# Filler rows of a routed feed-forward: one tile per expert written behind the final counts, in place of four tiles written ahead of them

## The chip, the cores and the metric

The kernel runs on one core of a Trainium2 chip. The metric is device time in microseconds (us), from the launch of the program to its end, as the median of several runs. A core has five engines that run their own instruction streams and meet only through semaphores: TensorE (PE; weight loads are listed as PEld), VectorE (DVE), ScalarE (ACT), GpSimd (POOL) and SyncE (SP), which here only issues transfers. Transfers are carried by 16 DMA engines.

## The reference

One transformer block over 32 batches of 256 tokens with 128 features. First comes a differential attention with 16 heads, behind an adaptive layer norm. Then comes a feed-forward with eight experts, of which each token uses two:

```
logits = einsum('bth,eh->bte', x, router_w) + router_b
topv, topi = top_k(logits, 2);  gates = softmax(topv)
for e in range(8):
    w = sum(gates * (topi == e), -1)
    h = silu(x @ gate_w[e].T) * (x @ up_w[e].T)
    acc = acc + (h @ down_w[e].T) * w
x = x + gb * acc
```

Which tokens go to which expert is known only from the data.

## The kernel before, in words

**The attention part** is a pipeline over batches. In iteration i every engine works on parts of batches i+3 to i-3, in 16 steps that the code numbers s = 0 to 15. The loop is unrolled for i from -4 to 34, so that each engine has one fixed instruction stream. The last stage of a batch, three iterations behind (`bR`), is the routing: VectorE picks the two experts of each token, ranks the tokens within their expert and adds the batch's counts to `carry`; its result `idx` says in which row of the DRAM tensor `rows_sorted` each token goes. GpSimd then scatters the batch's 512 rows there with four indirect transfers (L1650). Each expert has a region of its own in `rows_sorted`, which grows from its start.

**The feed-forward part** works on 71 tiles of 256 sorted rows (`FT`). For a tile SP loads the rows (L483 reads the tile's row number from a table, L484 issues the transfer), PE transposes them (L548), ScalarE and VectorE bring the expert's weights in two parts (`w_now`, L609 and L737), PE does the gate, up and down products (L535, L571), ScalarE applies the silu (L621) and the gates (L632), and GpSimd scatters the results to `pair_out` (L807). Six row buffers take turns: a load into one waits until the results of the tile six before it are stored (`pairs_stored`).

**The handover.** The first 12 tiles are drawn up early, from the counts after 28 of the 32 batches (`make_early_tables`, on VectorE in iteration 31, step 2). They contain full tiles only. Eight of them are worked on inside the last three iterations (32 to 34), in between the remaining attention and routing work, at steps listed in `EARLY_STEPS_OF`. The table of the other 59 tiles needs the final counts and is made by `make_tables` on VectorE in iteration 34, step 12; right behind it in VectorE's stream stands the work of tile 8.

**The fillers.** An expert's last tile is rarely full. So that its spare rows are not taken for tokens, `rows_sorted` must hold filler rows behind each expert's last token; their pair number lies out of bounds, and the scatter to `pair_out` drops them. Before the change VectorE copies `carry` to the integer tensor `endi` after batch 28, that is in iteration 31 (L1597), and SP, at the start of iteration 32, reads the eight numbers and issues for each expert one transfer of `AHEAD` = 8 blocks of 128 filler rows behind that count (L865 to L870): 1024 rows, of which the last three batches then overwrite what they need. GpSimd's scatter of batch 29 waits for these fills (L1648).

SP's stream in iterations 31 to 34 is, in order: rows of tiles 0 to 2; the fills; the modulation rows `mods` of batch 31 (L916); rows of tiles 3 to 5; rows of tiles 6 to 8; and behind the loop (`ffn_sp`) rows of tiles 9 to 11, the wait for the tables, the fills and all scatters (L509 to L512), and the rows of tile 12 onward.

Of the kernel before, what the change touches and what calls it, by code (L numbers as in the profile page):

```python
# [10 lines left out]
ALU = mybir.AluOpType  # L11
ACT = mybir.ActivationFunctionType
AX = mybir.AxisListType

P = 128
NB, SEQ, DIM = 32, 256, 128
# [23 lines left out]
FT = 2 * P  # L40
# [7 lines left out]

FFN_TILES = ROUTED // FT + NE - 1
LAST_PADS = FFN_TILES - ROUTED // FT  # L50
LATE = 3
AHEAD = (LATE * SEQ + FT) // P
FILLS = NE + 1
SORTED_ROWS = NE * REGION + LAST_PADS * FT
RW = DIM + 2
# [57 lines left out]
def adaln_block(nc, x, w_qk, w_v, w_o, lambdas, rms_col, router_w, router_b, gate_w, up_w, down_w,  # L113
                c_t, w_mod, max_ones, ident, mask_q, before, iota, ramp, pair_no, tile_no, filler, out):
    ctx = ExitStack()
    with ctx:  # L116
# [356 lines left out]
                for c in range(FIN_RING):  # L473
                    body(Tile(reg, c, FIN_RING))

        EARLY_STEPS = 21
        TABLE_STEPS = 19

        def load_rows(sp, j):
            if not (j.static and j.c < RING):  # L480
# [24 lines left out]
        def ffn_sp(sp):  # L505

            for c in range(3 * RING // 2, EARLY):
                load_rows(sp, Tile(None, c))
            sp.wait_ge(tables, TABLE_STEPS)  # L509
            sp.wait_ge(filled, 16 * FILLS)  # L510
            for i in range(2):
                sp.wait_ge(scattered[i].sem, scattered[i].per * NB // 2)  # L512

            def body(j):
                if t_active(j.plus(2)) and not (j.static and j.c + 2 < EARLY):
                    load_rows(sp, j.plus(2))

            tiles(sp, body)
            for r in range(RING):
                sp.wait_ge(pairs_stored[r], 32 * len(range(r, FFN_TILES, RING)))  # L520

            def final(g):
                if not g.static:

                    sp.wait_ge(fin_done, (g.n - FIN_RING) + 1)
                sp.dma_start(fin_in[:, g.slot, :].rearrange("p (b k) -> p b k", b=GROUP),
                             pair_out[bass.ds(g.n * GROUP * 2 * SEQ, GROUP * 2 * SEQ), :]
                             .rearrange("(b p r) c -> p b (r c)", b=GROUP, p=P)).then_inc(fin_loaded[g.slot], 16)

            groups(sp, final)  # L530
# [132 lines left out]
        def make_early_tables(dve):  # L663
# [3 lines left out]
            def step(ins):  # L667
                count[0] += 1
                ins.then_inc(early_tables, 1)
                dve.wait_ge(early_tables, count[0])  # L670
# [21 lines left out]
            step(V.tensor_tensor(used[:, 0:NE], used[:, 0:NE], ends[:], ALU.min))  # L692
            step(V.tensor_scalar(first_used[:], used[:, 0:1], float(FT), None, ALU.mult))
            step(V.tensor_scalar(base_row[:], tileno[:], float(FT), first_used[:], ALU.mult, ALU.add))
            assert count[0] == EARLY_STEPS, count

        def make_tables(dve):
# [15 lines left out]
            step(V.tensor_tensor(first[:], ends[:], used[:, 0:NE], ALU.subtract))  # L713

            step(V.tensor_scalar(jump[:], jump[:], float(FT), float(REGION), ALU.mult, ALU.add))
            for e in range(1, NE):
                step(V.tensor_tensor(first[:, e:e + 1], first[:, e:e + 1], first[:, e - 1:e], ALU.add))

            left = FFN_TILES - EARLY
            ge = table_view[:, 0:left * NE].rearrange("p (j e) -> p j e", e=NE)  # L720
# [114 lines left out]
        def _(sp):  # L835
# [26 lines left out]
                                 max_ones[3 * t:3 * t + SHIFTS]).then_inc(more_loaded, 16)  # L862

            def body(i):
                if i.c == NB:  # L865
                    sp.wait_ge(tables, 1)
                    for e in range(NE):
                        start = sp.value_load(endi[0:1, e:e + 1], min_val=0, max_val=NE * REGION - AHEAD * P)
                        sp.dma_start(rows_sorted[bass.ds(start, AHEAD * P), :].rearrange("(m p) r -> p m r", p=P),
                                     fill[:].unsqueeze(1).to_broadcast([P, AHEAD, RW])).then_inc(filled, 16)  # L870
                b = i.plus(4)
                if active(b) and b.n:

# [438 lines left out]
        def _(dve):  # L1312
# [171 lines left out]
            def body(i):  # L1484
# [7 lines left out]
                for s in range(NH):  # L1492
# [90 lines left out]
                    if s == 12:  # L1583
                        hrow = h2[:, bR.par].rearrange("p j t r -> p (j t) r")
                        if active(bR):

                            wait(dve, route, bR, 9)
                            V.reciprocal(hrow[:, 0:NT, DIM + 1], gden[:]).then_inc(route.sem, 1)
                            V.tensor_scalar(hrow[:, :, DIM].bitcast(I32), hrow[:, :, DIM].bitcast(I32), float(4 * SEQ), None, ALU.add)
                            wait(dve, route, bR, 10)  # L1590
                            V.reduce_sum(posf[:], posm[:], AX.X).then_inc(route.sem, 1)
                            wait(dve, route, bR, 12)
                            V.tensor_tensor(hrow[:, NT:2 * NT, DIM + 1], hrow[:, 0:NT, DIM + 1], gexp[:], ALU.mult).then_inc(route.sem, 1)
                            wait(dve, route, bR, 13)
                            V.tensor_copy(idx[:, bR.par, :], posf[:]).then_inc(route.sem, 1)
                            if bR.c == NB - LATE - 1:
                                V.tensor_copy(endi[:], carry[:]).then_inc(tables, 1)  # L1597
                    if s == 13 and active(b2):
                        normalise(b2, 0, 0, 0, 0)
# [19 lines left out]
        def _(pool):  # L1619
# [23 lines left out]
            def scatter(b, k):  # L1643
                if k == 0:
                    wait(pool, route, b, ROUTE_ROWS)
                    wait(pool, h2_copied, b)
                    if b.c == NB - LATE:
                        pool.wait_ge(filled, 16 * FILLS)  # L1648
                    settle(pool)
                G.indirect_dma_start(rows_sorted, bass.IndirectOffsetOnAxis(idx[:, b.par, k:k + 1].bitcast(U32), 0),  # L1650
                                     h2[:, b.par, k // NT, k % NT, :], None).then_inc(scattered[b.par].sem, 16)
# [103 lines left out]
```

## Time and profile before

| what | value |
|---|---|
| median of 3 runs | 1422.78 us (1418.82 to 1422.97) |
| profiled execution, whole | 1421.28 us |
| its span, first to last instruction | 1419.5 us |
| mean granted TensorE clock | 0.977 of full |
| busy share of the span | PE 93%, DVE 78%, ACT 69%, POOL 60% |

PE is busy nearly throughout. In the profile's 40 slices of 35.5 us each its busy share is nine tenths or more, but for the first and the last few slices and for two in the middle:

```
PE   2899999999999999999999999997698999999984
```

The two slices that read 7 and 6 cover about 958 to 1029 us. That is the handover from attention to feed-forward: iteration 31 ends near 995 us, iterations 32 to 34 follow, and from about 1071 us on only the feed-forward tiles run. Idle time of an engine is given with what released it; a row of the form "PE ... [8.16 <-DMA ...]" says that PE stood idle for 8.16 us before this instruction, until that transfer landed.

### The profile page before, as it was taken

The numbers are of one execution on the slowest core, as the hardware profiler recorded it, in microseconds if no ns is written. First come the engines' busy times: TensorE is split into PE (matmuls) and PEld (weight loads), VectorE is DVE, ScalarE is ACT, GpSimd is POOL, SyncE is SP. The second block draws the span as 40 slices with busy tenths as digits, with TensorE's granted clock in tenths as the row PEclk, the third lists the DMA queues.
The fourth block names the chain that finished last, engine by engine and source line by source line (L and its number), as shares of the span: only waits on it lengthen the run. The fifth ranks groups of instructions, "written<-read, shape, count | busy, mean of one in ns | idle before, by whom it ended". The sixth has DMA issues, their size and how long they took to land. (4 is left out here: it accounts for less than half of the span.)

```text
span 1419.5 us, 41284 instructions
## 1 busy us (share of the span) xinstructions
PE 1317.1 (93%) x13806; PEld 1067.1 (75%) x13807; DVE 1106.8 (78%) x2847; ACT 974.3 (69%) x2042; POOL 848.5 (60%) x1254
## 2 busy tenths in 40 slices
PE   2899999999999999999999999997698999999984
PEld 1577777777777777777777777775688999999973
DVE  5878788888888888888888888887577666666647
ACT  2477777787787877878778787776574555556540
POOL 3255677677676776767767677665374344344346
PEclk9999999999999999999999999999899999999995
DMA  5445445454454644444444444331922121121119
GB/s 139 119 108 142 124 130 141 125 148 132 129 144 124 152 109 118 121 112 126 109 116 119 117 121 111 102 88 39 147 56 55 51 54 51 50 55 52 52 42 340
DMA packets 168969, 155.14 MB, mean 109 GB/s; under 512 B 20387, under 2 KB 146217, under 8 KB 168788
## 3 DMA queue, kind: packets, MB, share of 16 engines
q1 hardware_dynamic: 148168, 124.53, 34.0%
q0 software_dynamic: 8640, 16.93, 3.9%
q10 hardware_dynamic: 11984, 11.42, 2.9%
q8 instruction: 98, 1.61, 0.5%
q14 instruction: 79, 0.65, 0.2%
HBM read 87.64 MB, written 66.07 MB: 108 GB/s over the span
## 5 line engine op out<-in xcount | busy, mean ns | idle before, releaser
L1186 ACT ACTIVATE probs<-p_exp 128x512 f32<-128x512 f32 x768 | 448.0, 603 | 134.4 <-PE p_exp L1006 117.5
L1640 POOL TENSOR_SCALAR_AFFINE_SELECT probs<-probs 128x256 f32<-128x256 f32 (+1 forms) x768 | 366.8, 486 | 278.1 <-ACT probs L1186 264.8
L1395 DVE TENSOR_REDUCE mx<-p_max 128x2 f32<-128x512 f32 x512 | 351.0, 687 | 135.9 <-PE p_max L980 134.8
L807 POOL DMA_INDIRECT pair_out<-probs,v x142 | 142.3, 1002 | 204.4 <-ACT probs L632 176.4
L1029 PE MATMUL p_out<-probs,v 128*32 128x256 f32 (+1 forms) x4096 | 220.2, 332 | 11.0 <-POOL probs L1640 3.1
L978 PE MATMUL p_max<-kt,qt 96*128 96x256 bf16 x1024 | 197.7, 274 | 22.4 <-DVE probs L1373 11.3
L1006 PE MATMUL p_exp<-qt,kt 100*128 100x256 bf16 x1024 | 195.3, 272 | 0.0
L1029 PEld LDWEIGHTS p_out<-probs,v 128*32 128x32 f32 x4096 | 112.3, 109 | 81.6 <-POOL probs L1640 20.4
L1398 DVE TENSOR_REDUCE mx<-p_max 128x4 f32<-128x512 f32 x256 | 172.7, 675 | 0.6 <-PE p_max L989 0.5
L1650 POOL DMA_INDIRECT rows_sorted<-h,idx x128 | 134.9, 1054 | 35.8 <-issue 19.3
L621 ACT ACTIVATE ot<-p_exp 128x512 f32<-128x512 f32 x142 | 84.9, 598 | 93.1 <-PE p_exp L535 88.9
L980 PE MATMUL p_max<-mask,idb 128*128 128x256 bf16 x512 | 140.4, 274 | 0.0
L535 PE MATMUL p_exp<-rows_hi,w_now 128*128 128x256 f32 x568 | 137.7, 305 | 1.2 <-DVE w_now L737 1.2
L978 PEld LDWEIGHTS p_max<-kt,qt 96*128 96x128 bf16 x1024 | 88.0, 100 | 67.2 <-issue 20.6
L535 PE MATMUL p_max<-rows_hi,w_now 128*128 128x256 f32 x568 | 125.6, 284 | 0.0
L737 DVE TENSOR_TENSOR w_now<-w_all,w_now 128x1024 fp32r<-128x1024 f32 x71 | 87.4, 1231 | 30.7 <-ACT w_now L609 30.3
L1006 PEld LDWEIGHTS p_exp<-qt,kt 100*128 100x128 bf16 x1024 | 100.0, 98 | 14.0 <-issue 0.4
L1176 ACT ACTIVATE ot<-p_out,out_scale 128x256 f32<-128x256 f32 x256 | 106.8, 473 | 0.0
L986 PE MATMUL p_max<-kt,qt 96*128 96x128 bf16 x1024 | 100.1, 220 | 4.7 <-DVE mx L1395 3.7
L1012 PEld LDWEIGHTS p_exp<-qt,kt 100*128 100x128 bf16 x1024 | 79.2, 97 | 30.2
L535 PEld LDWEIGHTS p_exp<-rows_hi,w_now 128*128 128x128 f32 x568 | 99.0, 192 | 1.6 <-issue 1.5
L1012 PE MATMUL p_exp<-qt,kt 100*128 100x128 bf16 x1024 | 99.1, 218 | 0.0
(190 smaller groups left out, 2783.8 us busy)
## 6 DMA issues: line engine op xcount, KB each, us to landing
qt<-q_parts SPq DMA_DIRECT2D x64, 384.0 KB
q_parts<-part_h SPq DMA_DIRECT2D x96, 128.0 KB, 2.0
kt<-k_parts SPq DMA_DIRECT2D x128, 96.0 KB
v<-rows_sorted SPq DMA_DIRECT2D x71, 130.0 KB, 2.2
q_parts<-part_m SPq DMA_DIRECT2D x64, 128.0 KB, 2.0
kt<-k_parts SPq DMA_DIRECT2D x128, 64.0 KB
kt<-pair_out SPq DMA_DIRECT2D x16, 512.0 KB, 8.5
mods<-mod_rows SPq DMA_DIRECT2D x32, 192.0 KB
```

The source lines that it names most:

```text
L535: m = nc.tensor.matmul(to[:, f * FT:(f + 1) * FT], w_now[:, par, w, kind, (f0 + f) * P:(f0 + f + 1) * P], rows[:, par, :], start=(k == 0), ...
L807: nc.gpsimd.indirect_dma_start(pair_out, bass.IndirectOffsetOnAxis(rows_in[j.slot][:, t, DIM:DIM + 1].bitcast(U32), 0), rows_out[:, j.slot ...
L978: nc.tensor.matmul(p_max[:, bank, t * SEQ:(t + 1) * SEQ], qt[0:QK_ROWS, slot, h8, P:SEQ], kt[0:QK_ROWS, slot, t, h8, :], start=(t == 0), s ...
L980: m = nc.tensor.matmul(p_max[:, bank, :].rearrange("p (t k) -> p t k", t=2)[:, :, P:SEQ], idb[:], mask4[:, 0:2, :], start=False, stop=True)
L1006: m = nc.tensor.matmul(p_exp[:, bank, t * SEQ:(t + 1) * SEQ], kt[0:ALL_ROWS, slot, t, h8, 0:P], qt[0:ALL_ROWS, slot, h8, :], start=True, s ...
L1012: m = nc.tensor.matmul(p_exp[:, bank, c:c + P], kt[0:ALL_ROWS, slot, t, h8 - 1 + hh, P:SEQ], qt[0:ALL_ROWS, slot, h8 - 1 + hh, P:SEQ], sta ...
L1029: m = nc.tensor.matmul(p_out[32 * j:32 * j + 32, g % 2, SEQ - n:SEQ], v[:, b.par, tile, 2 * g + j // 2, :], src, start=(tile == 0), stop=( ...
L1186: nc.scalar.activation(probs[:, g % 2, k, :], p_exp[:, k, :], ACT.Exp, scale=SCALE).then_inc(exp_done.sem, 1)
L1395: m = V.reduce_max(mx[:, w, 1, :, h8:h8 + 1].rearrange("p t o -> p (t o)"), p_max[:, bank, :].rearrange("p (t k) -> p t k", t=2), AX.X, ne ...
L1398: m = V.reduce_max(mx[:, w, 0, :, h8 - 1:h8 + 1], p_max[:, bank, :].rearrange("p (t h k) -> p t h k", t=2, h=2), AX.X, negate=True)
L1640: G.affine_select(out=blocks, in_=blocks, compare_op=ALU.is_ge, fill=zero, base=0, pattern=[[0, 2 if k < 2 else 4], [1, P]], channel_multi ...
L1650: G.indirect_dma_start(rows_sorted, bass.IndirectOffsetOnAxis(idx[:, b.par, k:k + 1].bitcast(U32), 0), h2[:, b.par, k // NT, k % NT, :], N ...
```

## The change

Three things change.

- **Where the fills stand and how large they are.** `AHEAD` becomes 2 blocks (256 rows, one tile). `endi` is copied after the last batch, in iteration 34. The eight fills move in SP's stream from the start of iteration 32 to `ffn_sp`, behind the rows of tile 11 and ahead of those of tile 12. GpSimd's wait for them ahead of the scatter of batch 29 goes.
- **The running sum over experts in `make_tables`** was seven dependent additions on single columns. It becomes a product with a triangular 8 x 8 matrix and one sum over the free axis.
- **That matrix** (1 where the column's expert number is at most the row's) is made by one more step at the end of `make_early_tables`, in a part of `early_ge` that is free by then.

The transfers that SP issues, around the old place of the fills, before (`endi` the counts, `mods` the modulation rows, `tile_row` the table of row numbers):

```order
L484 DMA v<-rows_sorted 128x2x130
L868 TENSOR_LOAD endi [waits tables]
L868 ISA x2
L869 ISA
L869 DMA rows_sorted<-fill 128x8x130
...
L916 DMA mods<-mod_rows 128x384 [waits h2_step]
L483 TENSOR_LOAD tile_row [waits pv_done]
L483 ISA x2
L484 ISA
L484 DMA v<-rows_sorted 128x2x130
```

The same place after:

```order
L483 DMA v<-rows_sorted 128x2x130
L917 DMA mods<-mod_rows 128x384 [waits h2_step]
L482 TENSOR_LOAD tile_row [waits pv_done]
L482 ISA x2
L483 ISA
L483 DMA v<-rows_sorted 128x2x130
```

Between the rows of tile 2 and those of tile 3 the eight fills and their wait for `tables` are gone. Their new place in SP's stream, after the change, between the rows of tile 11 and those of tile 12:

```order
L483 DMA v<-rows_sorted 128x2x130
L510 TENSOR_LOAD endi [waits tables]
L510 ISA x2
L511 ISA
L511 DMA rows_sorted<-fill 128x2x130
...
L482 TENSOR_LOAD tile_row [waits scattered1,scattered0,pairs_stored0,filled,tables]
L482 ISA x2
L483 ISA
L483 DMA v<-rows_sorted 128x2x130
```

The load of tile 12 already waited for `filled` and `tables` before; now the fills are issued right in front of it. VectorE's stream at `make_tables`, before:

```order
L1595 CAST idx<-posf 128x4 [waits route]
L708 TENSOR_TENSOR ends<-carry,posm_ramp 128x8 [waits route]
...
L715 TENSOR_SCALAR jump<-jump 128x8 [waits tables]
L717 TENSOR_TENSOR first<-first 128x1 [waits tables] x7
L723 TENSOR_TENSOR kt<-tileno,first 128x472 [waits exp_ps,tables]
```

and after:

```order
L1596 CAST idx<-posf 128x4 [waits route]
L1598 CAST endi<-carry 128x8
L714 TENSOR_TENSOR ends<-carry,posm_ramp 128x8 [waits route]
...
L721 TENSOR_SCALAR jump<-jump 128x8 [waits tables]
L722 TENSOR_TENSOR early_ge<-early_ge,first 128x64 [waits tables]
L724 TENSOR_REDUCE first<-early_ge 128x8 [waits tables]
L730 TENSOR_TENSOR kt<-tileno,first 128x472 [waits exp_ps,tables]
```

The copy to `endi` has come in ahead of the chain, and two steps stand where seven stood. The diff:

```diff
--- before.py
+++ after.py
@@ -48,8 +48,7 @@
 
 FFN_TILES = ROUTED // FT + NE - 1
 LAST_PADS = FFN_TILES - ROUTED // FT
-LATE = 3
-AHEAD = (LATE * SEQ + FT) // P
+AHEAD = FT // P
 FILLS = NE + 1
 SORTED_ROWS = NE * REGION + LAST_PADS * FT
 RW = DIM + 2
@@ -473,8 +472,8 @@
                 for c in range(FIN_RING):
                     body(Tile(reg, c, FIN_RING))
 
-        EARLY_STEPS = 21
-        TABLE_STEPS = 19
+        EARLY_STEPS = 22
+        TABLE_STEPS = 14
 
         def load_rows(sp, j):
             if not (j.static and j.c < RING):
@@ -506,6 +505,11 @@
 
             for c in range(3 * RING // 2, EARLY):
                 load_rows(sp, Tile(None, c))
+            sp.wait_ge(tables, 1)
+            for e in range(NE):
+                start = sp.value_load(endi[0:1, e:e + 1], min_val=0, max_val=NE * REGION - AHEAD * P)
+                sp.dma_start(rows_sorted[bass.ds(start, AHEAD * P), :].rearrange("(m p) r -> p m r", p=P),
+                             fill[:].unsqueeze(1).to_broadcast([P, AHEAD, RW])).then_inc(filled, 16)
             sp.wait_ge(tables, TABLE_STEPS)
             sp.wait_ge(filled, 16 * FILLS)
             for i in range(2):
@@ -692,6 +696,8 @@
             step(V.tensor_tensor(used[:, 0:NE], used[:, 0:NE], ends[:], ALU.min))
             step(V.tensor_scalar(first_used[:], used[:, 0:1], float(FT), None, ALU.mult))
             step(V.tensor_scalar(base_row[:], tileno[:], float(FT), first_used[:], ALU.mult, ALU.add))
+            step(V.tensor_tensor(early_ge[:, 0:NE, :], tileno[:, 0:NE].unsqueeze(2).to_broadcast([P, NE, NE]),
+                                 tileno[:, 0:NE].unsqueeze(1).to_broadcast([P, NE, NE]), ALU.is_ge))
             assert count[0] == EARLY_STEPS, count
 
         def make_tables(dve):
@@ -713,8 +719,9 @@
             step(V.tensor_tensor(first[:], ends[:], used[:, 0:NE], ALU.subtract))
 
             step(V.tensor_scalar(jump[:], jump[:], float(FT), float(REGION), ALU.mult, ALU.add))
-            for e in range(1, NE):
-                step(V.tensor_tensor(first[:, e:e + 1], first[:, e:e + 1], first[:, e - 1:e], ALU.add))
+            step(V.tensor_tensor(early_ge[:, 0:NE, :], early_ge[:, 0:NE, :],
+                                 first[:].unsqueeze(1).to_broadcast([P, NE, NE]), ALU.mult))
+            step(V.reduce_sum(first[:], early_ge[:, 0:NE, :], AX.X))
 
             left = FFN_TILES - EARLY
             ge = table_view[:, 0:left * NE].rearrange("p (j e) -> p j e", e=NE)
@@ -862,12 +869,6 @@
                                  max_ones[3 * t:3 * t + SHIFTS]).then_inc(more_loaded, 16)
 
             def body(i):
-                if i.c == NB:
-                    sp.wait_ge(tables, 1)
-                    for e in range(NE):
-                        start = sp.value_load(endi[0:1, e:e + 1], min_val=0, max_val=NE * REGION - AHEAD * P)
-                        sp.dma_start(rows_sorted[bass.ds(start, AHEAD * P), :].rearrange("(m p) r -> p m r", p=P),
-                                     fill[:].unsqueeze(1).to_broadcast([P, AHEAD, RW])).then_inc(filled, 16)
                 b = i.plus(4)
                 if active(b) and b.n:
 
@@ -1593,7 +1594,7 @@
                             V.tensor_tensor(hrow[:, NT:2 * NT, DIM + 1], hrow[:, 0:NT, DIM + 1], gexp[:], ALU.mult).then_inc(route.sem, 1)
                             wait(dve, route, bR, 13)
                             V.tensor_copy(idx[:, bR.par, :], posf[:]).then_inc(route.sem, 1)
-                            if bR.c == NB - LATE - 1:
+                            if bR.c == NB - 1:
                                 V.tensor_copy(endi[:], carry[:]).then_inc(tables, 1)
                     if s == 13 and active(b2):
                         normalise(b2, 0, 0, 0, 0)
@@ -1644,8 +1645,6 @@
                 if k == 0:
                     wait(pool, route, b, ROUTE_ROWS)
                     wait(pool, h2_copied, b)
-                    if b.c == NB - LATE:
-                        pool.wait_ge(filled, 16 * FILLS)
                     settle(pool)
                 G.indirect_dma_start(rows_sorted, bass.IndirectOffsetOnAxis(idx[:, b.par, k:k + 1].bitcast(U32), 0),
                                      h2[:, b.par, k // NT, k % NT, :], None).then_inc(scattered[b.par].sem, 16)
```

## Rows read from the trace of the kernel before

**Rows 1.** Busy time of each engine by stretch; the last three: granted clock, DMA share, rate.

```profile
core 0: us, PE busy (x) PEld busy (x) DVE busy (x) ACT busy (x) POOL busy (x), PEclk, DMA share, GB/s
...
1012.00:1021.00 9.00, 0.84 (x8) 0.64 (x7) 2.32 (x15) 1.23 (x2) 3.53 (x4) 0.76 1.10 169
1021.00:1028.00 7.00, 7.00 (x40) 6.91 (x41) 4.41 (x17) 4.14 (x9) 0.00 (x0) 0.58 0.09 21
...
1110.00:1350.00 240.00, 240.00 (x2082) 240.00 (x2081) 166.44 (x248) 141.81 (x249) 97.73 (x99) 1.00 0.19 52
```

**Rows 2.** Who waited for whom, PE, 985 to 1075 us: total us, times, longest.

```profile
PE p_exp L548 <- DMA v<-rows_sorted: 8.2, 1, 8.2
```

**Rows 3.** SP's transfers in order of time: start us, us, line, out<-in, count.

```profile
983.28 2.73 SPq L484 DMA_DIRECT2D v<-rows_sorted  x3
991.96 15.90 SPq L869 DMA_DIRECT2D rows_sorted<-fill  x8
1007.91 3.18 SPq L916 DMA_DIRECT2D mods<-mod_rows  x1
1011.85 3.03 SPq L484 DMA_DIRECT2D v<-rows_sorted  x3
```

**Rows 4.** Transfers, 985 to 1075 us: count, KB each, median us to landing.

```profile
rows_sorted<-fill SPq DMA_DIRECT2D x8, 520.0 KB, 10.2
```

**Rows 5.** All row loads at L484: us from issue to landing.

```profile
DMA to landing us min/median/max: 2.1/2.2/9.0
```

**Rows 6.** POOL in order of time at 997 us.

```profile
997.47 0.68 POOL L1681 TENSOR_TENSOR h<-h,mods 128x256 f32<-128x256 f32 x1
```

**Rows 7.** PE in order of time around the long wait.

```profile
1012.48 0.28 PE L535 MATMUL p_max<-rows_hi,w_now 128*128 128x256 f32 x1
1020.92 0.69 PE L548 MATMUL p_exp<-idf,v 128*128 128x128 f32 x2 [8.16 <-DMA v<-rows_sorted]
...
1031.63 0.63 PE L1092 MATMUL p_mix<-idf,on_tok 128*128 128x128 f32 x4 [1.09 <-DVE on_tok L1502]
```

**Rows 8.** VectorE in order of time, 1012 to 1032 us.

```profile
1014.49 0.17 DVE L1564 TENSOR_TENSOR both<-chosen 128x16 bf16<-128x16 f32 x1
1021.65 0.42 DVE L749 CAST rows_hi<-p_exp 128x256 fp32r<-128x256 f32 x1 [6.99 <-PE p_exp L548]
...
1024.27 0.69 DVE L760 TENSOR_TENSOR kt<-ot,p_max 128x512 f32<-128x512 f32 x1 [1.74 <-PE p_max L535]
...
1030.80 0.68 DVE L1502 TENSOR_TENSOR on_tok<-o,rstd 128x512 f32<-128x512 f32 x1
```

**Rows 9.** VectorE in order of time at make_tables.

```profile
1062.02 0.17 DVE L1595 CAST idx<-posf 128x4 int32<-128x4 f32 x1
1062.22 0.17 DVE L708 TENSOR_TENSOR ends<-carry,posm_ramp 128x8 f32<-128x8 f32 x1
...
1063.71 1.32 DVE L717 TENSOR_TENSOR first<-first 128x1 f32<-128x1 f32 x7
1065.07 0.65 DVE L723 TENSOR_TENSOR kt<-tileno,first 128x472 f32<-128x472 f32 x1
```

**Rows 10.** PE in order of time behind make_tables and at tile 12.

```profile
1069.17 0.66 PE L548 MATMUL p_exp<-idf,v 128*128 128x128 f32 x2 [4.12 <-DVE rows_lo L751]
...
1087.11 0.38 PE L548 MATMUL p_exp<-idf,v 128*128 128x128 f32 x2
```

**Rows 11.** VectorE at the early tables.

```profile
975.16 0.25 DVE L682 TENSOR_TENSOR early_ge<-tileno,first 128x96 f32<-128x96 f32 x1
...
977.38 0.26 DVE L694 TENSOR_SCALAR base_row<-tileno,first_used 128x71 f32<-128x71 f32 x1
```

**Rows 12.** PE waiting behind the early tables.

```profile
978.24 0.27 PE L1055 MATMUL p_mix<-idb,nm 128*32 128x128 bf16 x2 [3.96 <-DVE xtmp L1512]
```

**Rows 13.** The copy to endi: duration ns min/median/max, first and last start.

```profile
L1597 DVE CAST endi<-carry x1: 383/383/383, 990.8 to 990.8; 128x8 int32<-128x8 f32 x1
```

**Rows 14.** SP loading the rows of tiles 11 and 12.

```profile
1061.14 10.81 SPq L484 DMA_DIRECT2D v<-rows_sorted  x2
```

## The prediction

> **What bounds the kernel now.** I read the busy shares by slice first. PE is busy nearly throughout, so a change is worth what it does to PE's idle time; the only idle stretch away from the two ends is the handover. The table by stretch then shows where: between 1012 and 1021 us PE works 0.84 of 9.00 us while the DMA engines are full (share 1.10, 169 GB/s); from 1110 to 1350 us it works all 240 us [rows 1]. The list of waits gives the reason, one wait of 8.2 us for the rows of a tile [rows 2]. The transfers that SP issues show which rows: SP spends 991.96 to 1007.86 us on the eight fills, then 3.18 us on the modulation rows, and issues the rows of tile 3 only at 1011.85 us [rows 3]. The fills carry 8 x 520 KB and land 10.2 us after issue at the median [rows 4]. A row load usually lands in 2.2 us, and once in 9.0 [rows 5]: 1011.85 + 9.0 = 1020.85, and at 1020.92 PE starts to transpose tile 3 [rows 7]. So tile 3 is late twice through the fills, by a late issue and by a slow landing.
>
> **The change part by part.** All sums are in the profiled execution's own time, 1421.28 us with a span of 1419.5 us.
>
> *The fills leave the start of iteration 32.* SP's next transfer, the modulation rows, then waits only for GpSimd's second step on batch 29's rows, which ends at 997.47 + 0.68 = 998.15 us [rows 6]. Three row loads took 2.73 us to issue, with 0.4 us for the last one's own instruction, so one follows the other in about 1.2 us [rows 3]; tile 3's transfer is issued near 999.7 us. It lands near 1002 us with the usual 2.2 us and near 1009 us with the worst 9.0 [rows 5]. PE is ready for it at 1012.76 us, the end of its last product before the wait [rows 7]. Both are early enough, so this wait of 8.16 us goes as a whole; the bound on what a queue could still do to tile 3 does not reach PE.
>
> What is late next? While PE stood, VectorE went on with routing work up to 1014.49 + 0.17 = 1014.66 us, and only then stood idle, 6.99 us, for PE's transposed rows [rows 8]. In the new kernel these rows are there by about 1013.3 us, so VectorE runs from 1014.66 us on: it gains 6.99 us. Its next step but one waited another 1.74 us for PE's products [rows 8]. PE did those after the wait at a granted clock of 0.58 on average over 1021 to 1028 us [rows 1], that is mostly at the lower of its two levels, 1.2 GHz. If PE starts them at 1012.8 us at the upper level, they are done before VectorE's two conversions (0.42 us each, 1014.7 to 1015.6 us), and this wait goes too. VectorE's chain then leads to its normalised rows at 1030.80 us, and PE waits for these (1.09 us, at 1031.63 us) [rows 7, 8]. So the whole handover behind comes earlier by VectorE's 6.99 + 1.74 = 8.73 us. PE alone would gain 8.16 us and the low clock's cost, about 7.00 x (1 - 0.58) = 2.9 us, in all 11.1 us [rows 1, 7]. The lower end is 8.16 us less any new low-clock stretch. I take 8.7, VectorE's, because its row shows PE waiting for it already in the old kernel.
>
> *`make_tables`.* Seven additions take 1.32 us and the next step begins 1065.07 - 1063.71 = 1.36 us after the first [rows 9]. In their place stand a product and a sum over 64 elements. The nearest row is the early tables' step on 96 elements, 0.25 us [rows 11]; with 0.03 us between dependent steps that makes 2 x 0.25 = 0.50 to 0.56 us, so 0.8 us are saved. The copy to `endi` now stands ahead of the chain. It took 0.38 us once [rows 13], while its neighbour of half the size takes 0.17 and the next step follows 0.20 us after that [rows 9]; between 0 and 0.4 us, I take 0.2. Net gain 0.6 us. It counts, since behind `make_tables` PE stands idle for 4.12 us until VectorE's rows of tile 8 are ready [rows 10]. Both bounds together: 0.3 to 0.9 us.
>
> *The early tables' extra step.* 64 elements, so at most 0.25 us as above, and 0.03 us between steps [rows 11]. It is on the path: the scaled output that follows it on VectorE is what PE waits 3.96 us for [rows 12]. Cost 0.25 us; the bounds are 0.15 and 0.5, since a write by a busy neighbour could stretch it.
>
> *The fills' new place.* They now stand in front of tile 12's rows, and behind them are queued on SP all later row loads. `endi` is ready about 1062.5 us on the old time axis (0.2 us behind the step at 1062.22 [rows 9]); SP is free then, tile 11 having been issued at 1061.14 us [rows 14]. A fill of 256 rows has the shape and size of a row load, the other way round, so I give it the row load's 1.2 us of issue: eight take 9.6 us, to 1072.5 us, and land by 1075 us with 2.2 us and by 1082 us with 9.0. Tile 12's rows then are issued at 1076 us instead of about 1071.6 us (the second of the two loads of 10.81 us [rows 14]) and land at 1078 us, with the slow figures at 1092 us. PE asks for them at 1087.11 us [rows 10]. By the usual figures 9 us remain, cost 0. By the slow ones it is 5 us late. I take the usual ones, since the eight transfers together move a quarter of the old bytes at 133 KB per 1.2 us, 111 GB/s, under the 169 GB/s that the engines moved when full [rows 1]. GpSimd's removed wait cost nothing before: the fills had landed by 1021 us.
>
> The sum: 8.7 + 0.6 - 0.25 = 9.05, so 1421.28 - 9.1 = 1412.2 us. The profiled execution was 1.5 us below the median of the three runs, 1422.78, and inside their spread; I keep 1412.2.
>
> A rule bears on the fills' price. A row load, 130 KB, lands in 2.2 us [rows 5]; a 520 KB fill among its seven fellows took 10.2 [rows 4]. The Trainium skill, "DMA: Bandwidth & Descriptors", section "Anatomy of one DMA", splits a transfer into a fixed 2.0 us, mostly the wait for the last byte's receipt, and bytes over 436 GB/s. By that a 130 KB fill costs an estimated 2.3 us and a 520 KB fill 3.2 us, so quartering the bytes would save little of each, and the old fills would not have held tile 3 for 9 us. For a single transfer the trace agrees; for the eight together it does not, so the sum goes by the trace; by the rule the new place costs 0 as well.
>
> **The rivals.**
>
> *A new low clock.* With the stall gone PE runs ahead of VectorE and stands instead about 1 to 2 us before the normalised rows. For it: PE's clock was low after each long wait [rows 1]. Against: only the 8.16 us wait is known to bring the low level in these rows, and at 1.09 us nothing is shown. A stretch like that of 1021 to 1028 us costs 2.9 us, so 1415.1 us. The Trainium skill, "TensorE: Matmul & The Clock Gate", section "The HAM clock gate", says that the throttled clock is the default and activity releases it, which speaks for this rival.
>
> *PE decides, not VectorE.* If VectorE's routing work is itself done sooner once the DMA engines are free, PE's 11.1 us come through: 11.1 + 0.6 - 0.25 = 11.45, so 1409.8 us. Against it, VectorE has in-order work up to 1014.66 us.
>
> *The gain is given back at tile 12.* The smaller fills land no better than worked at the slow end, tile 12's rows come 5 us late at 1092 us, and PE's clock falls again for 2.9 us: 1421.28 - 9.1 + 7.9 = 1420.1 us, no change.
>
> *Slower.* The same place, but issue and landing of a fill do not shrink with its bytes at all: the old set took 991.96 to about 1020.8 us, 28.8 us from first issue to the end of the jam [rows 3, 7]. From 1062.8 us that is 1091.6, tile 12's issue 1 us later and a landing of 9.0 us give 1101.6 us, 14.5 us after PE is ready; with the low clock 17.4 us are lost against 9.1 gained: 1429.6 us. It decides from the point where tile 12's rows land later than 1087.11 + 9.1 = 1096.2 us. Against it: full engines were what slowed the old set, and a quarter of the bytes does not fill them as long.
>
> **How the numbers follow.** The forecast has 0.58, the low clock 0.17, PE's full gain 0.08, the gain given back 0.12, slower 0.05. Measurement tells about 0.3%, 4.3 us, from no change; the bound against the median of before is 1418.5 us. The first three cases lie below it, which makes faster 0.83; the fourth makes same 0.12 and the fifth slower 0.05. The range for 8 in 10 goes from 1409 (PE's full gain and a little below) to 1418 us (the low clock and some part of the fourth case).
>
> **What would show it.** In the new profile the wait for row loads at tile 3 is absent and the stretch behind it runs at the full clock; SP issues the rows of tiles 3 to 5 right behind the modulation rows, some 12 us earlier than before; PE's wait for the normalised rows grows from 1.09 us to about 2. Tile 12's rows land well before PE asks for them, with the eight fills issued in under 10 us. The wait behind `make_tables` is some 0.6 us shorter, the one behind the early tables 0.25 us longer. Wrong would be a new wait of PE for row loads at tile 12 or later, or a low clock in iteration 33 that was not there.

## The result and the profile after

The changed kernel takes 1412.14 us (median of 5 runs, 1411.13 to 1412.85) against 1422.97 us (5 runs, 1418.82 to 1424.86) for the kernel before on the same chip: a ratio of 0.9927, 95% interval 0.991 to 0.9943, so it is 0.7% faster, and the interval lies clear of 1. On the chip of the second set of experiments the same pair gave 1411.36 and 1418.22 us, ratio 0.9951 (0.9934 to 0.9967). The profiled execution is the one of 1411.13 us, span 1409.3 us, mean granted clock 0.980.

First the table by stretch, which answers to [rows 1]; its last three columns are granted clock, DMA share and GB/s.

```profile
998.00:1004.00 6.00, 4.63 (x46) 4.31 (x38) 3.93 (x7) 4.08 (x6) 2.74 (x2) 1.00 0.39 85
1012.00:1021.00 9.00, 6.76 (x58) 6.29 (x57) 7.17 (x31) 7.72 (x15) 4.22 (x5) 1.00 0.13 37
1054.00:1062.00 8.00, 3.12 (x19) 2.73 (x18) 6.93 (x13) 1.14 (x4) 6.17 (x7) 0.78 0.56 161
1062.00:1067.00 5.00, 5.00 (x31) 5.00 (x31) 1.91 (x2) 2.33 (x5) 0.09 (x1) 0.66 0.28 66
1100.00:1340.00 240.00, 240.00 (x2082) 240.00 (x2081) 166.21 (x249) 141.93 (x249) 97.92 (x99) 1.00 0.20 52
```

In 1012 to 1021 us PE now works 6.76 of 9 us at full clock, with the DMA engines at a share of 0.13. The largest pause that is left in the handover lies at 1054 to 1067 us. SP's transfers in order of time, to be held against [rows 3, 14]:

```profile
999.76 0.35 SPq L917 DMA_DIRECT2D mods<-mod_rows  x1
1000.87 50.44 SPq L483 DMA_DIRECT2D v<-rows_sorted  x9
1052.81 8.86 SPq L511 DMA_DIRECT2D rows_sorted<-fill  x8
1065.13 31.33 SPq L483 DMA_DIRECT2D v<-rows_sorted  x8
```

and the landing times in us, of the row loads at L483, against [rows 5]:

```profile
DMA to landing us min/median/max: 2.1/2.2/3.8
```

and of the fills at L511, against [rows 4]:

```profile
DMA to landing us min/median/max: 2.3/3.3/4.1
```

Tile 3's rows are issued 11 us earlier, no row load takes over 3.8 us, and the eight fills go out in 8.9 us. PE's list of waits from 985 to 1075 us has no transfer near its head, in place of [rows 2]:

```profile
PE p_exp L552 <- DVE rows_lo L758: 4.7, 2, 3.3
PE p_out L1030 <- ACT ot L1177: 2.4, 3, 0.8
PE p_mix L1093 <- DVE on_tok L1503: 1.9, 1, 1.9
```

PE in order of time, rows picked out, which answers to [rows 7, 10]:

```profile
1013.67 0.17 PE L1143 MATMUL p_mix<-both,beforeb 128*128 128x16 bf16 x1 [0.26 <-DVE both L1565]
1021.42 0.63 PE L1093 MATMUL p_mix<-idf,on_tok 128*128 128x128 f32 x4 [1.87 <-DVE on_tok L1503]
1058.13 0.41 PE L552 MATMUL p_exp<-idf,v 128*128 128x128 f32 x2 [3.28 <-DVE rows_lo L758]
1060.14 0.55 PE L539 MATMUL p_exp<-rows_hi,w_now 128*128 128x256 f32 x1 [1.60 <-DVE w_now L744]
1062.84 3.16 PE L575 MATMUL p_out<-wd,kt 128*128 x16
1067.25 0.38 PE L552 MATMUL p_exp<-idf,v 128*128 128x128 f32 x2
1072.09 0.38 PE L552 MATMUL p_exp<-idf,v 128*128 128x128 f32 x2
1076.94 0.38 PE L552 MATMUL p_exp<-idf,v 128*128 128x128 f32 x2
```

The second row is the forecast one: the wait for the normalised rows grew from 1.09 us [rows 7] to 1.87. VectorE in order of time at make_tables, against [rows 9, 13]:

```profile
1051.82 0.17 DVE L1596 CAST idx<-posf 128x4 int32<-128x4 f32 x1
1051.90 0.16 DVE L1598 CAST endi<-carry 128x8 int32<-128x8 f32 x1
1052.02 0.17 DVE L714 TENSOR_TENSOR ends<-carry,posm_ramp 128x8 f32<-128x8 f32 x1
...
1053.51 0.23 DVE L722 TENSOR_TENSOR early_ge<-early_ge,first 128x64 f32<-128x64 f32 x1
1053.77 0.22 DVE L724 TENSOR_REDUCE first<-early_ge 128x8 f32<-128x64 f32 x1
1054.02 0.65 DVE L730 TENSOR_TENSOR kt<-tileno,first 128x472 f32<-128x472 f32 x1
```

The two steps take 1054.02 - 1053.51 = 0.51 us where seven took 1.36. From `idx` to the first step of make_tables it is 1052.02 - 1051.82 = 0.20 us, as it was without the copy to `endi` (1062.22 - 1062.02 [rows 9]): the copy is free.

Where the 10.2 us of span went can be followed by the start of the same PE work in both traces, after less before:

| PE work | before | after | difference |
|---|---|---|---|
| transposes of the normalised rows, iteration 32 | 997.58 | 998.11 | +0.53 |
| first product on `ot` in iteration 32 (L1039, now L1040) | 1006.15 | 1005.18 | -0.97 |
| transposes of the normalised rows, iteration 33 | 1031.63 | 1021.42 | -10.21 |
| transpose behind make_tables (tile 10) | 1069.17 | 1058.13 | -11.04 |
| transpose of tile 13 | 1087.11 | 1076.94 | -10.17 |
| end of the span | 1419.5 | 1409.3 | -10.2 |

So 1.50 us are won at the head of iteration 32, 9.24 at the stall, 0.83 at make_tables, and this 0.83 is lost again within three tiles.

### The profile page after: what moved, and what is told of

Same layout as the page of the kernel before. It is cut to its first block and busy times, and to the rows that moved or that the text cites. A ratio compares the mean times of both kernels' runs of the same rounds, so it can differ in the third digit from the quotient of the medians.

```text
span 1409.3 us, 41279 instructions
## 1 busy us (share of the span) xinstructions
PE 1316.6 (93%) x13806; PEld 1065.7 (76%) x13807; DVE 1106.2 (78%) x2843; ACT 974.0 (69%) x2042; POOL 848.5 (60%) x1254
```

## The experiments

My theory: the gain is the fills' alone. Their 8 x 520 KB in iteration 32 held SP's queue and the DMA engines; in the new place they are too small to hurt; the two-step sum is worth under 1 us. Rivals: the sum carries part of it; the place alone matters and not the size; order in SP's queue alone, or traffic alone, made the stall. The first four kernels ran on one chip (kernel before: 1419.5 us, 1416.72 to 1420.78), the next four on another (1418.22 us, 1417.17 to 1421.23).

**e1: the fills alone.** The changed kernel with the old sum:

```diff
-            step(V.tensor_tensor(early_ge[:, 0:NE, :], early_ge[:, 0:NE, :],
-                                 first[:].unsqueeze(1).to_broadcast([P, NE, NE]), ALU.mult))
-            step(V.reduce_sum(first[:], early_ge[:, 0:NE, :], AX.X))
+            for e in range(1, NE):
+                step(V.tensor_tensor(first[:, e:e + 1], first[:, e:e + 1], first[:, e - 1:e], ALU.add))
```

> Changed kernel with the old running sum (seven additions, no triangular matrix): only the fills are changed. Theory (the gain is the stall at tile 3 that the old fills made, plus what the fills' traffic cost at the start of iteration 32): 1412 to 1413 us, no wait of PE for row loads at tile 3, and behind make_tables PE waits about 4.1 us as before. Rival (the shorter table chain carries a part of the gain, as the sum of the prediction had it, 0.35 us net): 1412.5. Second rival (the tables carry more than 1 us, since PE stands idle there): 1413.5 or more.

Measured 1411.17 us (4 runs), ratio 0.9945 (0.9929 to 0.9962): the whole gain, as far as these runs can tell. PE's wait behind make_tables is 4.13 us, as before [rows 10]. Behind the wait for the normalised rows, 1.88 us here, a stretch at low clock does follow in this execution, as the table by stretch of e1 shows (0.72 from 1020 to 1026 us; 1.00 in the changed kernel's first profile in the same place, and 0.72 again in its second, a_after below):

```profile
1020.00:1026.00 6.00, 5.89 (x37) 5.90 (x38) 2.03 (x3) 1.68 (x4) 3.33 (x3) 0.72 0.14 37
```

**e2: the sum alone.** The same edit on the kernel before, the other way round.

> Kernel before with only the running sum in two steps and its triangular matrix: the fills stand in the old place. Theory: PE still waits about 8 us for the rows of tile 3; VectorE's chain in make_tables is 0.85 us shorter and so is PE's wait behind it (3.3 in place of 4.1 us), the early tables 0.25 us longer; the time is 1422 to 1423 us, no change that can be measured. Rival (the running sum is worth 2 us or more because it shortens a low-clock stretch): 1421 or less.

Measured 1419.23 us (10 runs), ratio 0.9997 (0.9988 to 1.0007): no change. The interval reaches from 1.7 us gained to 1.0 us lost, so it rules out the rival's 2 us, but not the 0.35 us net of the prediction. The stall at tile 3 was 4.89 us here, where about 8 was expected. PE's wait behind make_tables is 3.27 us, 0.85 shorter than before, and no run shows that at the end.

**e3: small fills in both places.** The changed kernel with eight more fills of 256 rows where the old ones stood.

```diff
+                if i.c == NB:
+                    sp.wait_ge(tables, 1)
+                    for e in range(NE):
+                        start = sp.value_load(endi[0:1, e:e + 1], min_val=0, max_val=NE * REGION - AHEAD * P)
...
+                    if b.c == NB - LATE:
+                        pool.wait_ge(filled, 16 * (NE + 1))
```

> Changed kernel with eight more fills of one tile per expert at the old place, the start of iteration 32, behind the counts of batch 28, and GpSimd's old wait for them: separates the size of the old fills from their place. Theory (the jam of 4.2 MB made the stall): the small fills take SP about 9 us from 992 us on and land in 2 to 4 us, tile 3's rows are issued near 1003 us and land by 1007 us, PE does not wait for them at 1012 us; 1412 to 1413 us, as the changed kernel. Rival (the place decides: whatever is issued ahead of the rows of tile 3 there makes them late): a wait of 2 us or more for row loads at tile 3 and 1415 us or more. Third possibility (register loads of the expert table are slowed by any fill traffic, which costs the start of iteration 32 its 1.9 us): 1414 us, with loads of over 500 ns on ScalarE.

Measured 1412.21 us (4 runs), ratio 0.9949 (0.9933 to 0.9966). SP's transfers in order of time in e3:

```profile
990.68 8.33 SPq L877 DMA_DIRECT2D rows_sorted<-fill  x8
999.05 0.47 SPq L924 DMA_DIRECT2D mods<-mod_rows  x1
1000.57 3.03 SPq L484 DMA_DIRECT2D v<-rows_sorted  x3
```

With a quarter of the bytes the old place is harmless, and tile 3 is not waited for. So the smaller size is enough by itself; e5 shows that the order is, too.

**e4: big fills in the new place.** `AHEAD = FT // P` becomes `4 * FT // P` in the changed kernel.

> Changed kernel with the fills at the new place but as large as before, 1024 rows per expert. This is the place from which the prediction's slower cases were priced. Theory (the time of the fills goes by their bytes, at some 150 to 170 GB/s): the fills take 26 to 29 us from 1052.8 us on, tile 12's rows are issued near 1081 us and land by 1084 us, PE, which asks at 1077 us, waits about 6 to 8 us and works at the low clock for some us after: 1419 to 1423 us. Rival (the fills' place at the handover was the only thing that hurt): no wait at tile 12 and 1412 us.

Measured 1423.49 us (7 runs), ratio 1.0028 (1.0017 to 1.004): slower. SP's transfers in e4:

```profile
1054.91 17.06 SPq L511 DMA_DIRECT2D rows_sorted<-fill  x8
1080.86 14.11 SPq L483 DMA_DIRECT2D v<-rows_sorted  x5
```

PE at tile 12 in order of time, and then the table by stretch, both of e4:

```profile
1083.11 0.66 PE L552 MATMUL p_exp<-idf,v 128*128 128x128 f32 x2 [8.72 <-issue]
```

```profile
1054.00:1080.00 26.00, 15.34 (x111) 14.58 (x109) 14.75 (x32) 8.77 (x16) 12.43 (x12) 0.82 1.06 204
```

This is the mechanism of the prediction's slower rival, at a smaller price: the stall is not removed but moved to tile 12, with 8.72 us of PE's time where the rival had 14.5, and the kernel is 4.0 us slower than before where the rival had 8.3. The row names "issue", but PE starts at 1083.11 us, one landing time of 2.2 us behind SP's issue at 1080.86 us, so the wait is that for tile 12's rows.

**The changed kernel again (a_after)**, on the second chip.

> The changed kernel again, beside the next three and on their chip, as what they are compared with. Expected 1412 us, 8 to 11 us under the kernel before.

Measured 1411.36 us (4 runs), as told above. Its profile ends at 1409.2 us, as the first one does (1409.3), but on another way. PE comes to iteration 32 2.00 us earlier (transposes of the normalised rows at 996.11 us), and loses most of it behind the wait for the normalised rows of iteration 33 (1.87 us, at 1019.39 us), where this execution has the low clock. The table by stretch of a_after, against 1.00 in the first profile:

```profile
1020.00:1026.00 6.00, 5.71 (x36) 5.70 (x36) 2.28 (x4) 1.64 (x5) 2.59 (x3) 0.72 0.15 37
```

From those transposes to the next tile's PE takes 6.74 us here and 5.07 in the first profile. So this kernel does have the low clock in iteration 33, in one execution and not in another.

**e5: the old fills, behind the rows.** The kernel before, with the fills moved three row loads down SP's queue; size and iteration are kept.

```diff
                 for c in range(RING // 2, RING):
                     load_rows(sp, Tile(None, c))
+                sp.wait_ge(tables, 1)
+                for e in range(NE):
...
```

> The kernel before, with its eight fills of 520 KB left in iteration 32 but issued behind the rows of tiles 3 to 5 instead of ahead of them. If the stall at tile 3 was made by the order in SP's queue (rows issued at 1011.85 us because the fills took until 1007.91), the rows are issued near 1000 us, land in 2 to 4 us and the wait of 8.2 us is gone; the fills then end some 15 us later and hold up only the scatter of the last batches and the rows of tile 6, which have room: 1410 to 1416 us. If it was made by the traffic itself (eight fills in flight slow every row load and every register load, wherever they stand), the rows issued just ahead of them would still land late, the wait would move by a few us at most, and the time stays at 1418 to 1421 us.

Measured 1414.8 us (9 runs), ratio 0.9977 (0.9966 to 0.9988), within the first theory's 1410 to 1416 us (one of the nine took 1419.55). The wait at tile 3 is gone, and no row load takes over 2.7 us. So the order in the queue made the stall, with fills of the old size; but the fills' traffic, now at 1003 to 1027 us, does not go free. GpSimd in order of time in e5:

```profile
1029.11 1.01 POOL L1649 DMA_INDIRECT rows_sorted<-h,idx  x1 [5.88 <-DMA rows_sorted<-fill]
...
1033.71 0.77 POOL L1669 TENSOR_TENSOR xres<-xres,xtmp 128x256 f32<-128x256 f32 x1
```

GpSimd's scatter waits 5.88 us for the fills, and the residual sum behind it starts at 1033.71 us, against 1028.14 us in the changed kernel. VectorE waits 1.8 us for that, and PE 1.54 us for VectorE. The medians of e5 and the changed kernel differ by 3.4 us (1414.8 - 1411.36), and their profiles by 3.6 at the end. But in the profiles e5 is already 1.6 us later at 1004.77 us (1003.16 in a_after), as its fills begin, through low clock ahead of them. So some 2 us are left that the big fills can have cost behind the rows; shrinking them takes that away too.

**Two more profiles of the kernel before (b_before, b_before2)**, since e2's profile had a stall of only 4.9 us.

> The kernel before, unchanged, for a second profile of it. If the size of the stall at tile 3 is set by how long the eight fills of 520 KB happen to take in an execution, TensorE's wait there and the landing of tile 3's rows vary between executions of this same kernel: 8.2 us and 9.0 us in the first profile, 4.9 us and 7.6 us in the kernel with the new sum alone, so something between 4 and 9 us here, with the fills' issue between 14 and 16.5 us. If instead the new sum had shortened the stall, this profile shows 8.0 to 8.4 us again.

> The kernel before once more, for a third profile: the same two readings. Under the first the wait at tile 3 lies between 4 and 9 us and differs from the other profiles by over 0.5 us, and the low clock at the head of iteration 32 (998 to 1004 us) is there, longer or shorter; under the second the wait is 8.0 to 8.4 us.

Single runs of 1420.37 and 1418.33 us. PE's wait at tile 3, first in b_before and then in b_before2:

```profile
1019.10 0.69 PE L548 MATMUL p_exp<-idf,v 128*128 128x128 f32 x2 [6.98 <-DMA v<-rows_sorted]
```

```profile
1017.98 0.69 PE L548 MATMUL p_exp<-idf,v 128*128 128x128 f32 x2 [7.11 <-DMA v<-rows_sorted]
```

Four executions with the old fills stalled 8.16 [rows 7], 6.98, 7.11 and 4.89 us, with 15.90 [rows 3], 14.44, 14.25 and 14.64 us for the fills' issue. So the new sum did not shorten the stall in e2. The low clock at the head of iteration 32, expected in b_before2, was not there (1.00). The size of the removed stall varies by over 3 us between executions; that is large enough for the gain to read 10.8 us on one chip and 6.9 on another, but no run shows that it is the reason.

**e6: make_tables spread.** The changed kernel's largest pause in the handover was the two waits of 3.28 and 1.60 us at make_tables, so: the steps of make_tables one by one behind the halves of tiles 8 to 14 on VectorE. That needs 18 early tiles in place of 12, and SP's wait for the tables, the fills and the scatters moves with them from the rows of tile 12 to those of tile 18.

```diff
-EARLY = 12
+EARLY = 18
...
+            tables_left = make_tables(dve)
...
                 for part in range(3):
                     tile_dve(dve, j, part)
+                    if j.static and j.c < EARLY and part != 1:
+                        next(tables_left, None)
```

> The changed kernel with 18 early tiles in place of 12, and with the steps of make_tables issued one at a time behind the halves of tiles 8 to 14 on VectorE, in place of all of them in one block in iteration 34. Theory: the block of 6 us on VectorE makes TensorE wait for rows_lo and w_now (3.3 and 1.6 us by the changed kernel's list of waits) and the lower clock of 1062 to 1067 us follows from those waits; spread out, each step lies in VectorE's idle time, TensorE's waits go, the clock stays up and the run ends 5 to 7 us earlier than the changed kernel: 1405 to 1407 us. Rival: VectorE is itself the bound in these tiles, so that spreading moves the same 6 us along, or the lower clock comes anyway behind another wait: 1410 to 1413 us.

Measured 1405.3 us (4 runs), ratio 0.9917 (0.9897 to 0.9938), 6.1 us under the changed kernel. The table by stretch in e6, which answers to the third and fourth rows of the first fence:

```profile
1054.00:1062.00 8.00, 7.59 (x65) 7.38 (x64) 5.93 (x13) 4.44 (x10) 6.48 (x6) 1.00 0.54 161
1062.00:1067.00 5.00, 4.06 (x36) 3.85 (x35) 3.22 (x8) 2.50 (x5) 3.95 (x4) 1.00 0.38 96
```

The pause and the low clock behind it are gone; what the spreading and the larger number of early tiles each did, this run does not separate. What is left is a wait of 0.9 us for tile 12's row load behind the fills. The fills are at work beside it at the same 161 GB/s, so they were no part of the pause.

**e7: both tables spread.** e6, with the 22 steps of the early tables issued three to a head over heads 1 to 8 of iteration 31.

```diff
-                    if i.c == SNAP + 3 and s == 2:
-                        make_early_tables(dve)
+                    if i.c == SNAP + 3 and s in range(1, 9):
+                        next(early_left, None)
```

(the same two lines at three places of the head).

> The kernel with the spread make_tables, and with the 22 steps of the early tables also issued one at a time, three to each head of iteration 31, in place of one block behind head 2. Theory: that block (5 us of VectorE, behind which TensorE waits 1.5 to 4 us near 978 us and runs part of the time at the lower clock) goes into VectorE's idle time, so the run ends 2 to 4 us before that of the spread make_tables alone: 1401 to 1405 us. Rival: each step, of 0.2 us with its own start, delays the chain of row maxima and exponentials that bounds the iterations, so nothing is won or 1 to 2 us are lost: 1405 to 1409 us.

Measured 1402.05 us (4 runs, 1401.83 to 1403.22), ratio 0.9889 (0.9873 to 0.9906), 9.3 us under the changed kernel on the same chip: the fastest kernel here. PE's wait behind the early tables [rows 12], 1.48 us in the changed kernel, is no longer in its list. Between the profiles of e6 and e7, 1.84 us of the gain stand by the middle of iteration 31 (PE's products on `both`, 987.61 and 985.77 us), 0.35 of them already at 957 us, ahead of any change. Another 1.67 us are the low clock behind the wait for the normalised rows: 6.74 us to the next tile's transposes in e6, 5.07 in e7. Those are the two times that the changed kernel's own two profiles have there, so nothing shows that the spreading brought this part.

## Why the prediction came out as it did

*The fills leave iteration 32.* The stall went as argued: rows issued behind the modulation rows at 1000.87 us (worked 999.7; GpSimd's step ahead of them took 1.74 us in place of 0.68), landed in 2 to 4 us, and no wait at tile 3. VectorE set the limit, as argued. The full clock behind was there in one of the two profiles (see the rivals). From `both` to the normalised rows VectorE took 1030.80 - 1014.49 = 16.31 us [rows 8] and now, by the same two rows of its timeline, 1020.59 - 1013.35 = 7.24:

```profile
1013.35 0.17 DVE L1565 TENSOR_TENSOR both<-chosen 128x16 bf16<-128x16 f32 x1
1013.44 0.41 DVE L756 CAST rows_hi<-p_exp 128x256 fp32r<-128x256 f32 x1
...
1020.59 0.68 DVE L1503 TENSOR_TENSOR on_tok<-o,rstd 128x512 f32<-128x512 f32 x1
```

9.07 us won, against 6.99 + 1.74 = 8.73 worked: both waits gone, and 0.34 us more, since the same steps now start closer behind each other (`w_now` 0.60 us behind `kt`, before 0.77).

*Not in the sum: the head of iteration 32.* Another 1.50 us were won some 15 us before the stall, of which the prediction has nothing. Time from the normalised rows' transposes to the first product on `ot` (997.58 to 1006.15 us before), with PE's wait for `rows_lo` in it and the clock of 998 to 1004 us:

| kernel | fills in flight then | wait for rows_lo | clock | time |
|---|---|---|---|---|
| before | yes | 1.94 | 0.72 | 8.57 |
| b_before | yes | 1.94 | 0.72 | 8.75 |
| b_before2 | yes | 1.94 | 1.00 | 7.86 |
| e5 | no | 1.37 | 0.72 | 7.69 |
| after | no | 1.37 | 1.00 | 7.07 |

The six other executions without large fills here and at full clock take 7.03 to 7.19 us, e3 with small fills in flight among them. So the wait and what goes with it are worth about 0.8 us and belong to the large fills; about 0.7 us are the low clock, which comes in some executions with the fills and without. (In e2 the low clock began earlier, 0.52 in this stretch, and the wait was 0.91 us: 8.01 us in all.) The wait is 0.57 us longer before, because ScalarE's copy of the expert weights starts 0.40 us later against the transposes (0.96 us ahead of them, 1.36 after the change) and VectorE's step on them takes 1.43 us in place of 1.23. Ahead of ScalarE's copy stands its register load of `tile_exp`, before and then after (duration in ns, min/median/max):

```profile
L608 ACTq TENSOR_LOAD <-tile_exp x71: 273/278/1154, 995.1 to 1364.5; - x71
```

```profile
L612 ACTq TENSOR_LOAD <-tile_exp x71: 273/278/488, 995.6 to 1354.3; - x71
```

The longest of each is the load at this place: 1.15 us at 995.1 us before, 0.49 at 995.6 after. That the loads' length comes from the traffic is supported by e3 (at most 0.56 us with small fills in the same place) and e5 (0.49 us here, and up to 1.00 us from 1003 us on, when its fills are in flight).

*make_tables.* The step was mis-sized within its bounds: 0.83 us in place of 0.6, as the copy to `endi` is free. But what the prediction did with it failed: it counted this as won at the end, because PE waits behind the block, and the 0.83 us were gone by tile 13. PE runs its next products in part at the low clock with either sum (0.68 in 1062 to 1067 us in e1, 0.66 after), and from tile 10 to tile 13 it took 17.94 us before, 18.60 in e1 with the old sum and 18.81 after. From its products on `both` in iteration 34 (1059.84 us before, 1049.62 after) to tile 13 PE takes 26.97 to 27.94 us in the five profiles with the old sum (before, b_before, b_before2, e1, e5) and 27.12 to 27.47 in four with the new (after, a_after, e2, e3): means 0.1 us apart. Why the gain is lost there is not shown. e6 shows that the term was the wrong one to look at: spreading the block was worth 6.1 us, and shortening it by 0.85 us leaves the wait and the low clock behind it.

*The early tables' extra step.* VectorE's step is 0.27 us with its gap (forecast 0.25). All of it reaches PE, as forecast. From its products near 957 us to those behind the early tables PE takes 20.86 us in e1 and 20.87 in b_before2, which lack the step, and 21.13 to 21.15 in after, a_after, e3 and e6, which have it and run the stretch ahead of it alike. The forecast's own profile cannot show it: there PE runs the transposes at 970.50 us faster (0.66 us against 1.12), and its wait behind them is another (3.96 us [rows 12] against 1.48).

*The fills' new place.* 8.86 us of issue (worked 9.6), landing 3.3 us at the median (usual figure 2.2), cost 0: right. But the slack was misread. The row at 1087.11 us [rows 10] that I took for tile 12 is tile 13's transpose; tile 12's stood at 1082.26 us. In the changed kernel its rows are issued at 1065.13 us, land near 1067.4 and are asked for at 1072.09: 4.7 us to spare, not 9. The rival at tile 12 was thus weighed with twice the room it had; e4 shows its price. By the Trainium skill, "DMA: Bandwidth & Descriptors", section "Anatomy of one DMA", such a fill alone takes an estimated 2.3 us and one of 520 KB 3.2 us; the section's figures are for transfers issued by GpSimd, and SP issues these. Eight in a row landed in 3.3 us at the median here and 10.1 in e4, so the measured times are 1.0 us over the estimate in the one case and three times it in the other.

*The rivals.* A new low clock: it came, though the prediction gave it 0.17 and called it a sign of being wrong. It is absent from the first profile of the changed kernel and there in the second, behind the same wait of 1.87 us (clock 0.72 in 1020 to 1026 us), and in e1, e3, e4, e5 and e6 (0.72 to 0.75); of the kernels without the stall only the first profile and e7 lack it. From the transposes of the normalised rows to the next tile's it costs 1.44 to 1.69 us (6.51 to 6.76 against 5.07), about half of the 2.9 us it was priced at; the sum of the forecast has no term for it. PE deciding: no, VectorE did. Given back at tile 12, and slower: not at this size; e4 is their case.

*The sum.* Forecast 8.7 + 0.6 - 0.25 = 9.05 us. Measured on the two profiled executions -0.53 + 1.50 + 9.24 + 0.83 - 0.87 = 10.17. The -0.53 is 0.42 us of delay ahead of any change and 0.11 that the two profiles differ by behind the early tables. So the sum missed 1.1 us: the head of iteration 32 (1.50) was not in it, and make_tables brought nothing. That the predicted time agrees to 0.1 us is partly luck: the changed kernel's median lies 1.0 us above its profiled execution, the stall in the execution that the forecast started from was the longest of the four seen, and the clock alone changes a single stretch by up to 1.7 us between two executions of one kernel.

What stays open: why the clock at the head of iteration 32 is low in some executions. It was low in before, b_before, e2 and e5, and full in b_before2 and in all that have the changed kernel's fills; nothing tried here tells chance from a cause in the waits ahead of it. In before, b_before and e5 PE had waited 3.95 to 3.96 us near 978 us; the executions with the full clock had a wait of 1.13 to 1.48 us there, or none. Just as open is the low clock of 1020 to 1026 us, which two profiles of one kernel do not share.

## What to carry to other kernels

A large transfer that nobody waits for soon is not free when it stands in a queue ahead of a small one that somebody does: shrink it to the bytes that are needed, and then its place hardly matters (e3); at the old size it stalls in the new place too (e4). Before shortening a serial chain by a step or two, ask whether it must be one block; spreading two such chains over idle moments of VectorE, with more early tiles, measured 9.3 us here, of which 1.7 us may be the clock, where shortening one gave nothing that could be measured. When slack is read off a repeating row, count the rows to be sure whose it is.

## What the hardware showed unexpectedly

- Register loads from a tile in SBUF, 0.28 us at the median on ScalarE and 0.30 on VectorE, took up to 1.15 and 1.11 us while eight 520 KB fills were in flight (before, at 995 us). A compute engine that has no transfer to wait for is then delayed by them all the same.
- SP's issue slows with full engines: in e4 the issuing instruction of a fill took 1.1 us at the median and 2.1 at most, in the kernel before 0.61 and 2.53, against 0.37 us for the small fills.
- With eight fills of 520 KB in flight the DMA engines moved 169 [rows 1] to 208 GB/s (e5, 1003 to 1027 us), and such fills landed in 8 to 10 us each (medians of 8.2 in b_before to 10.2 [rows 4]), a row load ahead of them in the queue in at most 2.7 us (e5) and one behind them in up to 9.9 (b_before).
